# Second cross attention of a fused decoder: scores in row groups, values and key sums in column groups

## Chip, cores and metric

One Trainium2 chip, 8 cores, one launch. Each core computes 128 of the 1,024 output rows (batch 2, sequence 512) and recomputes what it needs of the layers ahead of them. The metric is the device time of the slowest core in microseconds (us).

## What is computed

Two decoder layers (attention, cross attention, mixture of experts; then delta-rule attention, cross attention, mixture of experts), with a layer norm after each. The change is in the second cross attention, which has 16 heads of 8 columns and 77 context rows:

```
Qp = query @ Wq + bq
K = _l2norm(key @ Wk + bk);  V = value @ Wv + bv;  Q = _l2norm(Qp)
scores = einsum('bhqd,bhkd->bhqk', Q, K) * HEAD_DIM ** -0.5     # 16 heads of 8
attn = softmax(scores);  out = einsum('bhqk,bhkd->bhqd', attn, V) @ Wo + bo
x = out + Qp                                                    # then a layer norm
```

## The kernel before, in words

Every engine has its program written out by hand, in order, with named semaphores between them. PE is TensorE, ACT ScalarE, DVE VectorE, POOL GpSimd. After the delta-rule attention a core has one tile of 128 queries, and the second cross attention is one chain over that tile.

**Layout.** The 16 heads times 77 context rows are laid end to end: `EP` = 1,232 (head, key) pairs, in `EK` = 10 chunks of 128. `e_kT` holds for each pair a column of 128 feature rows, which is zero except in the 8 rows of its own head; so one chunk of scores is one 128x128 product of `e_kT` with the turned queries `e_q`. A chunk touches two or three heads. `e_vb` holds for each pair a row with the 8 value columns of its head (others zeroed by the table `vmask`), and 16 further columns with a one for its head: the product of the exponentials with `e_vb` gives 128 columns of values and 16 sums.

**Made early.** `e_kv` (keys and values) comes beside the first mixture of experts, with a memset of 16 columns of ones in `e_keys` (L1140). Later, in the delta-rule attention, PE spreads the values over the chunks (L1675, four groups `VG` of 3, 3, 3 and 1 chunks, two PSUM banks in turn, so that the third and fourth group wait for ScalarE's copies of the first and second, L712). 19 dummy matmuls (`keep_warm(W[8])`, L1395) follow in PE's order, then the triangular solves (L1690). GpSimd masks the values (L484) and then splits expert weights (L489).

**The chain of the tile.** PE multiplies by Wq (L1872); ScalarE squares and sums (L790); DVE and GpSimd make the root (L865, L430); DVE scales (L1329), adds `e_bo` to the unscaled queries for the residual (L1330) and adds a row to `res` (L1331). PE turns the scaled queries (L1875), ScalarE copies them (L792, `e_q`). PE makes ten score products into banks 3, 4, 5 (L1879), which tell ScalarE after four, eight and ten chunks; ScalarE's exponentials (L796) follow in three instructions. PE starts the output sum with the residual (L1885, identity times `pre`, bank 2), then ten products of the exponentials, as weights, with `e_vb`, summed in bank 6 (L1892). DVE takes the reciprocal of the 16 sums (L1334) and multiplies (L1335) into `e_o`; PE turns that (L1895), ScalarE copies it (L800, `e_oT`), PE multiplies by Wo on top of the residual (L1897). DVE's layer norm begins with L1341. 17 and 3 dummy matmuls (L1395) stand around the turn to the last mixture of experts (L1389), whose first product is L1919.

An f32 product stands in the trace as two weight loads (PEld) and two matmul records (PE): L1879 has 20 of each for 10 products.

Of the kernel before, what the change touches and what calls it, by code (L numbers as in the profile page):

```python
# [11 lines left out]
ALU = mybir.AluOpType  # L12
ACT = mybir.ActivationFunctionType
# [9 lines left out]
P = 128  # L23
B, S, D = 2, 512, 128
HT = S // P
OT = HT - 1
CTX, CD = 77, 96
# [21 lines left out]
EH = 16  # L49
EP = EH * CTX  # L50
EK = (EP + P - 1) // P
# [42 lines left out]
def program(nc, a):  # L94
    ctx = ExitStack()
    with ctx:
        def sb(name, shape, dt=FP):
            return ctx.enter_context(nc.sbuf_tensor(name, shape, dt))
# [4 lines left out]
        ps = ctx.enter_context(nc.psum_tensor("ps", [P, 8, 512], FP))  # L103


        ident = sb("ident", [P, P])
        tabs = sb("tabs", [P, TTOT])
        cols = sb("cols", [P, len(COLS)])
        valid = sb("valid", [P, HT])
        rows = sb("rows", [P, RTOT])  # L110
        spread = sb("spread", [CTX, EK * P])
# [16 lines left out]
        we = sb("we", [P, 2, 128])  # L128
        wekv = sb("wekv", [CD, 256])

        def tab(n):
            return tabs[:, TOFF[n][0]:TOFF[n][0] + TOFF[n][1]]

        def row(n):
            return rows[:, ROFF[n][0]:ROFF[n][0] + ROFF[n][1]]
# [8 lines left out]
        pre = sb("pre", [P, HT, D])  # L144
        bn6 = sb("bn6", [P, B * HT, 6])
        bn2 = sb("bn2", [P, B * HT, 2])
        rt = sb("rt", [P, 3, 64])
# [35 lines left out]
        cut = Carve(arena, 0, ARENA)  # L183
# [5 lines left out]
        cut = Carve(arena, 0, ARENA)  # L189
# [12 lines left out]
        cut = Carve(arena, FROOM, ARENA)  # L202
        hp = cut(2 * 2 * C0 * 512 // 2).bitcast(F16).rearrange("p (a s c n) -> p a s c n", a=2, s=2, n=512)

        cut = Carve(arena, FROOM, ARENA)
# [17 lines left out]
        cut = Carve(arena, max(b_end, FROOM + 4096), ARENA - FSLOTS * FW)  # L223
# [2 lines left out]

        cut = Carve(cwf, 0, NE * 2 * F0)
        d_m, d_X = cut(NC, GK), cut(NM, 2 * CH)
        e_kT, e_vb, e_pT = cut(EK * P), cut(EK, 144), cut(EK, P)
        e_qs, e_q, e_o, e_oT = cut(D), cut(P), cut(D), cut(P)  # L230

        INV_A, INV_X, INV_T = (wx, 2048), (wx, 3072), (cwf, NE * 2 * F0 - 256)
        assert cut.at <= INV_T[1]
# [4 lines left out]
        d_g = flat[:, 0:HT * GH * 96].rearrange("p (t n) -> p t n", t=HT)  # L238
        d_L = flat[:, 2048:2048 + 2 * NM * CH].rearrange("p (m j) -> p m j", j=2 * CH)
        d_oT = wx[:, 3 * S + P:3 * S + 3 * P].rearrange("p (w n) -> p w n", w=2)  # L240
        e_kv = sb("e_kv", [CTX, 272])
        e_k1 = sb("e_k1", [P, CTX])
        e_sq = sb("e_sq", [CTX, 128])
        VG = [(k, min(k + 3, EK)) for k in range(0, EK, 3)]

        FS = 4
        f_hid = flat[:, 0:FS * C1 * P].rearrange("p (a c n) -> p a c n", a=FS, c=C1)
# [7 lines left out]
        def s(name):  # L255
            if name not in sems:
                sems[name] = sem(name)
            return sems[name]
# [31 lines left out]
        def need(eng, *names):  # L290
            for n in names:
                if n in LATER_NAMES:

                    eng.wait_ge(s("in_later"), 16 * len(LATER))
                elif n in BEHIND_NAMES:
                    eng.wait_ge(s("in_behind"), 16 * len(BEHIND))
                else:
                    eng.wait_ge(s("in_" + n), 16)
# [118 lines left out]
        def _(pool):  # L417
# [63 lines left out]
            vm = tab("vmask").rearrange("p (k n) -> p k n", k=EK)  # L481
            for n, (k0, k1) in enumerate(VG):
                pool.wait_ge(s("e_side"), n + 2)
                nc.gpsimd.tensor_tensor(e_vb[:, k0:k1, :], e_vb[:, k0:k1, :], vm[:, k0:k1, :],  # L484
                                        ALU.mult).then_inc(s("e_vb"), 1)
            def f_low_part(e):

# [20 lines left out]
        def _(act):  # L508
# [48 lines left out]
            for g in range(2):  # L557
                act.wait_ge(s("b_fold_ps"), B_FOLD["k"] + g + 1)
                for k in range(2):
                    q = slice(XD * k, XD * k + XD)  # L560
                    ins = nc.scalar.activation(
                        b_kT[q, 4 * g:4 * g + 4, k, :],
                        ps[q, 6 + g, 0:4 * CTX].rearrange("p (c n) -> p c n", c=4), ACT.Copy)
# [6 lines left out]
            for g in range(2):  # L570
                act.wait_ge(s("b_fold_ps"), B_FOLD["vT"] + g + 1)
                for k in range(2):
                    q = slice(XD * k, XD * k + XD)
                    ins = nc.scalar.activation(
                        b_vT.rearrange("p (c n) -> p c n", n=XZ)[q, 4 * g:4 * g + 4, CTX * k:CTX * k + CTX],
                        ps[q, (4, 7)[g], 0:4 * CTX].rearrange("p (c n) -> p c n", c=4), ACT.Copy)
# [133 lines left out]
            for n, (k0, k1) in enumerate(VG):  # L710
                act.wait_ge(s("e_side_ps"), n + 2)
                nc.scalar.activation(e_vb[:, k0:k1, :],  # L712
                                     ps[:, 4 + n % 2, 0:144 * (k1 - k0)].rearrange("p (k n) -> p k n", n=144),
                                     ACT.Copy).then_inc(s("e_side"), 1)


# [2 lines left out]
            for t in range(HT):  # L719
                for h in range(GH):  # L720
                    ins = nc.scalar.activation(d_r[:, t, h, 0:GV], d_v[:, t, h, :], ACT.Copy,
                                               scale=k_root[:, GH * t + h:GH * t + h + 1])
# [67 lines left out]
            nc.scalar.activation(z[:, 0, :], ps[:, 1, 0:P], ACT.Square, accum_out=rt[:, 0, 48:49]).then_inc(s("e_qsq"), 1)  # L790
            act.wait_ge(s("e_q_ps"), 1)
            nc.scalar.activation(e_q, ps[:, 2, 0:P], ACT.Copy).then_inc(s("e_q"), 1)  # L792
            for k in range(0, EK, 4):
                w = min(4, EK - k)
                act.wait_ge(s("e_sc"), k // 4 + 1)
                nc.scalar.activation(e_pT[:, k:k + w, :].rearrange("p k n -> p (k n)"), ps[:, 3 + k // 4, 0:P * w],  # L796
                                     ACT.Exp).then_inc(s("e_exp"), 1)
            table(ACT.Silu)
            act.wait_ge(s("e_oT_ps"), 1)
            nc.scalar.activation(e_oT, ps[:, 7, 0:P], ACT.Copy).then_inc(s("e_oT"), 1)  # L800


            split_x(1, P, f_xs)
# [24 lines left out]
        def _(dve):  # L828
            done = [0]

            def link(ins, between=None):

                done[0] += 1
                ins.then_inc(s("dve_chain"), 1)
                at = done[0]
                if between:
                    between()
                dve.wait_ge(s("dve_chain"), at)
# [298 lines left out]

            def e_keys():
                o = ROFF["e_bk"][0]
                nc.vector.memset(e_kv[:, 256:272], 1.0)  # L1140
                dve.wait_ge(s("e_kv_ps"), 1)
                link(nc.vector.tensor_tensor(e_kv[:, 0:256], ps[0:CTX, 7, 0:256], rows[0:CTX, o:o + 256], ALU.add))
                link(nc.vector.scalar_tensor_tensor(e_sq[:, :], e_kv[:, 0:128], 1.0, e_kv[:, 0:128], ALU.mult, ALU.mult,
                                                    accum_out=K_SQ))
                nc.vector.tensor_scalar(K_SQ, K_SQ, 1e-24, None, ALU.max).then_inc(s("v_ready"), 1)  # L1145
                roots[0] += 1
# [81 lines left out]
            for sz in (2, 4, 8):  # L1228
                g, step = HB // (2 * sz), 2 * sz * (CH + 1)
                parts = 2 if sz == 8 else 1  # L1230
                w = sz // parts
# [88 lines left out]
            for h in range(GH):  # L1320
# [8 lines left out]
            nc.vector.tensor_scalar(e_qs, qp, yy, (D // EH) ** -0.5, ALU.mult, ALU.mult).then_inc(s("e_qs"), 1)  # L1329
            nc.vector.tensor_tensor(pre[:, OT, :], qp, row("e_bo"), ALU.add).then_inc(s("e_base"), 1)  # L1330
            link(nc.vector.tensor_tensor(res[:, OT, :], res[:, OT, :], row("e_b"), ALU.add))  # L1331
            dve.wait_ge(s("e_pv"), 1)
            den = rt[:, 0, 16:32]
            link(nc.vector.reciprocal(den, ps[:, 6, 128:144]))  # L1334
            nc.vector.tensor_tensor(e_o.rearrange("p (h d) -> p h d", h=EH),  # L1335
                                    ps[:, 6, 0:128].rearrange("p (h d) -> p h d", h=EH),
                                    den.unsqueeze(2).to_broadcast([P, EH, D // EH]), ALU.mult).then_inc(s("e_o"), 1)
            dve.wait_ge(s("e_y"), 1)

            y = ps[:, 2, 256:384]  # L1340
            link(nc.vector.bn_stats(bn6[:, OT, :], y))  # L1341
            means(OT, HT)
            nc.vector.scalar_tensor_tensor(z[:, OT, :], y, bn2[:, OT, 0:1], row("e_g"), ALU.subtract, ALU.mult)
# [38 lines left out]
        def _(pe):  # L1382
# [287 lines left out]
            for n, (k0, k1) in enumerate(VG):  # L1670
                if n >= 2:

                    pe.wait_ge(s("e_side"), n)
                for k in range(k0, k1):
                    ins = mm(ps[:, 4 + n % 2, 144 * (k - k0):144 * (k - k0) + 144],  # L1675
                             spread[:, 128 * k:128 * k + 128], e_kv[:, 128:272], start=True, stop=True)
                ins.then_inc(s("e_side_ps"), 1)


# [195 lines left out]
            nc.tensor.transpose(ps[:, 2, 0:P], e_qs, ident[:, :]).then_inc(s("e_q_ps"), 1)  # L1875
            pe.wait_ge(s("e_kT"), 1)
            pe.wait_ge(s("e_q"), 1)
            for k in range(EK):
                ins = mm(ps[:, 3 + k // 4, 128 * (k % 4):128 * (k % 4) + 128], e_kT[:, 128 * k:128 * k + 128], e_q,  # L1879
                         start=True, stop=True)  # L1880
                if k % 4 == 3 or k == EK - 1:
                    ins.then_inc(s("e_sc"), 1)

            pe.wait_ge(s("e_base"), 1)
            mm(ps[:, 2, 256:384], ident[:, :], pre[:, OT, :], start=True, stop=False)  # L1885
            pe.wait_ge(s("e_vb"), len(VG))
            for k in range(EK):
                if k % 4 == 0:

                    pe.wait_ge(s("e_exp"), k // 4 + 1)  # L1890
                w = min(128, EP - 128 * k)
                ins = mm(ps[:, 6, 0:144], e_pT[0:w, k, :], e_vb[0:w, k, :], start=(k == 0), stop=(k == EK - 1))  # L1892
            ins.then_inc(s("e_pv"), 1)
            pe.wait_ge(s("e_o"), 1)
            nc.tensor.transpose(ps[:, 7, 0:P], e_o, ident[:, :]).then_inc(s("e_oT_ps"), 1)  # L1895
            pe.wait_ge(s("e_oT"), 1)
            mm(ps[:, 2, 256:384], e_oT, we[:, 1, :], start=False, stop=True).then_inc(s("e_y"), 1)  # L1897


            keep_warm(W[14], 6)  # L1900
# [130 lines left out]
```

## Time and profile before

| | us |
|---|---|
| median of 3 runs | 203.61 (203.58 to 203.91) |
| the profiled execution, whole | 204.94 |
| its span on the slowest core, core 0 | 202.7 |
| spans of all cores | 200.4 to 202.7 |
| PE busy, core 0 | 187.2 (92%) |
| DVE busy / ACT busy / POOL busy | 137.7 / 132.9 / 53.0 |

The profile is of one execution; its span runs from the first to the last instruction of a core, and 2.24 us of the whole time lie around it. A line like L1879 is a line of the kernel. Busy times of PE include dummy matmuls, which keep its clock up.

### The profile page before, as it was taken

Reading aid. Unit: us, or ns where it says so; the run is one execution under the profiler, and the core shown is the slowest. Engines: PE = TensorE matmul, PEld = TensorE weight load, DVE = VectorE, ACT = ScalarE, POOL = GpSimd, SP = SyncE. Lnnn points to the kernel's source line nnn. Section 1 sums busy time; section 2 is a strip of 40 time slices with the busy share of each in tenths; the row PEclk is TensorE's granted clock in tenths of the full one; section 3 lists DMA queues with packets and bytes.
Section 4 is the critical chain, followed back from the end, with each engine's and each line's share of the span. In section 5 each row is a group of like instructions: output and inputs, shape, how many; then the busy total and the mean of one; then the engine's idle time right before and its main releaser. Section 6 shows DMA issues by size and latency. Waiting matters only on the chain.

```text
span 202.7 us, 5354 instructions; the slowest of 8 cores (200.4 to 202.7 us)
## 1 busy us (share of the span) xinstructions
PE 187.2 (92%) x2173; PEld 134.1 (66%) x2173; DVE 137.7 (68%) x402; ACT 132.9 (66%) x295; POOL 53.0 (26%) x52
## 2 busy tenths in 40 slices
PE   7999999798599999999999999889999998899891
PEld 2437967587495567677777865674987545749791
DVE  1915969769746489799999988897522355146974
ACT  2035969998821599998999997667354851506460
POOL 8400002243330000000041030420699535023371
PEclk9999999999969999999999999988999999999999
DMA  4999989303120000303039410000000000000000
GB/s 116 231 330 361 235 301 305 101 0 116 31 85 3 0 0 3 118 3 115 5 124 247 158 57 0 3 5 0 3 3 6 3 3 0 0 0 5 0 5 13
DMA packets 7376, 15.69 MB, mean 77 GB/s; under 512 B 1955, under 2 KB 4235, under 8 KB 7256
## 3 DMA queue, kind: packets, MB, share of 16 engines
q1 hardware_dynamic: 7352, 15.35, 25.2%
q8 instruction: 17, 0.28, 0.6%
q14 instruction: 7, 0.06, 0.1%
HBM read 15.28 MB, written 0.07 MB: 76 GB/s over the span
## 4 chain that ended last, share of the span: by engine, by line
PE 74%; DVE 14%; ACT 5%; issue 3%; POOL 2%; POOLq 0%; DVEq 0%; ACTq 0%
PE ps L1592 12%; PE ps L1579 12%; PE ps L1395 11%; PE ps L1690 5%; PE ps L1534 4%; PE ps L1490 3%; PE ps L1389 2%; PE ps L1498 2%; PE ps L1462 2%; PE ps L1675 2%; PE ps L1919 2%; PE ps L1767 1%; PE ps L1879 1%; PE ps L1892 1%; DVE hid L1363 1%
## 5 line engine op out<-in xcount | busy, mean ns | idle before, releaser
L1395 PE MATMUL ps<-warm 128*128 128x512 f16 (+1 forms) x171 | 43.0, 396 | 1.2 <-DVE warm L1024 1.2
L1395 PEld LDWEIGHTS ps<-warm 128*128 128x128 f16 x171 | 17.1, 104 | 19.3 <-issue 4.3
L1592 PEld LDWEIGHTS ps<-cwf,arena 128*128 128x128 f16 x432 | 24.8, 98 | 1.9
L649 ACT ACTIVATE hid<-ps,fb 128x512 f32<-128x512 f32 x36 | 24.0, 689 | 2.3 <-PE ps L1579 2.2
L1592 PE MATMUL ps<-cwf,arena 128*128 128x128 f16 x432 | 25.4, 219 | 0.0
L430 POOL TENSOR_TENSOR rt<-rt,minus_half 128x1 f32<-128x1 f32 (+2 forms) x9 | 8.6, 950 | 64.1 <-DVE rt L1145 46.5
L1128 DVE SCALAR_TENSOR_TENSOR arena<-hid,arena 128x512 f16<-128x512 f32 x36 | 23.2, 686 | 2.9 <-ACT arena L654 2.9
L1579 PE MATMUL ps<-arena,cwf 128*128 128x512 f16 x108 | 24.8, 379 | 0.0
L654 ACT ACTIVATE arena<-hid 128x512 f16<-128x512 f32 x36 | 21.8, 636 | 0.0
L436 POOL TENSOR_TENSOR arena<-arena,sm 128x616 f32<-128x616 f32 x8 | 9.7, 1216 | 39.7 <-DVE sm L1093 39.7
L1579 PEld LDWEIGHTS ps<-arena,cwf 128*128 128x128 f16 x108 | 10.3, 99 | 11.2
L600 ACT ACTIVATE arena<-ps,sm 128x77 f32<-128x77 f32 x64 | 15.0, 394 | 0.5 <-DVE sm L1086 0.5
L1534 PE MATMUL ps<-arena 128*128 128x128 f32 (+1 forms) x80 | 10.7, 287 | 2.4 <-DVE arena L1082 2.4
L1117 DVE SCALAR_TENSOR_TENSOR pre<-ps,comb,pre 128x128 f32<-128x128 f32 x40 | 11.7, 344 | 1.2 <-PE ps L1592 0.8
L489 POOL TENSOR_TENSOR arena<-arena 128x1152 f16<-128x1152 f32 x5 | 11.8, 2373 | 2.2 <-ACT arena L536 2.2
L1534 PEld LDWEIGHTS ps<-arena 128*128 128x128 f32 (+1 forms) x80 | 10.2, 201 | 3.1 <-DVE arena L1082 2.8
L1919 PE MATMUL ps<-hid,arena 128*128 128x128 f16 x162 | 10.5, 219 | 0.9 <-DVE hid L1363 0.9
L1490 PE MATMUL ps<-arena,xT 128*128 128x308 f32 x32 | 10.6, 421 | 0.0
L1919 PEld LDWEIGHTS ps<-hid,arena 128*128 128x128 f16 x162 | 9.4, 98 | 1.5 <-DVE hid L1363 1.2
L529 ACT ACTIVATE arena<-arena 128x1152 f16<-128x1152 f32 x9 | 10.4, 1155 | 0.0
L1086 DVE TENSOR_REDUCE sm<-ps 128x8 f32<-128x616 f32 x8 | 6.4, 796 | 5.3 <-PE ps L1490 5.2
L503 POOL TENSOR_TENSOR hid<-hid 128x384 f16<-128x384 f32 x8 | 7.2, 913 | 8.9 <-ACT hid L810 8.9
(292 smaller groups left out, 352.1 us busy)
## 6 DMA issues: line engine op xcount, KB each, us to landing
arena<-in_fw SPq DMA_DIRECT2D x9, 576.0 KB, 3.9
arena<-in_cw SPq DMA_DIRECT2D x5, 512.0 KB, 19.6
hid<-in_cw SPq DMA_DIRECT2D x4, 512.0 KB, 10.2
wx<-in_wxkv SPq DMA_DIRECT2D x1, 768.0 KB, 7.5
tabs<-in_tabs SPq DMA_DIRECT2D x1, 764.0 KB, 18.9
wx<-in_wxq SPq DMA_DIRECT2D x1, 512.0 KB, 8.5
wx<-in_wxo SPq DMA_DIRECT2D x1, 512.0 KB, 8.8
rows<-in_rows SPq DMA_DIRECT2D x1, 452.0 KB, 16.8
```

What stands on the lines that cost most here:

```text
L489: nc.gpsimd.tensor_tensor(fw[:, 1, e, :], f_stage[:, e % FSLOTS, :], fw[:, 0, e, :], ALU.subtract).then_inc(s("f_split_pool"), 1)
L600: ins = nc.scalar.activation(unit(u)[:, j, :], score_ps(u)[:, j // UC, j % UC, :], ACT.Exp, bias=per_head(u, B_MAX)[:, j:j + 1])
L649: nc.scalar.activation(hid[:, g % 2, c, :], ps[:, c, :], ACT.Gelu_apprx_tanh, bias=fb1[:, g, c:c + 1], scale=1.0 / (XS * WS)).then_inc(s(" ...
L654: nc.scalar.activation(hp[:, g % 2, 0, c - 1, :], hid[:, g % 2, c - 1, :], ACT.Copy, scale=HS).then_inc(s("c_high"), 1)
L1117: ins = nc.vector.scalar_tensor_tensor(pre[:, t, :], y, by, pre[:, t, :], ALU.mult, ALU.add)
L1128: nc.vector.scalar_tensor_tensor(hp[:, g % 2, 1, c, :], hid[:, g % 2, c, :], HS, hp[:, g % 2, 0, c, :], ALU.mult, ALU.subtract).then_inc(s ...
L1395: mm(ps[:, bank, at:at + w], warm[:, 0:128], warm[:, 0:w], start=start, stop=True, skip_group_check=not start)
L1490: ins = mm(ps[:, bank, 0:UC * CTX], xT[:, 128 * t:128 * t + 128], b_z[:, o:o + UC * CTX], start=False, stop=True, skip_group_check=True)
L1534: ins = mm(ps[:, Y_BANK[t], 0:128], b_pT[0:w, k, :], b_vo[0:w, k, :], start=(k == 0), stop=(k == XK - 1))
L1579: ins = mm(ps[:, c, :], cw[:, p, g, 128 * c:128 * c + 128], xs[:, q, :], start=(i == 0), stop=(i == 2))
L1592: ins = mm(ps[:, 4 + g % 2, 128 * t:128 * t + 128], hp[:, g % 2, p, c, 128 * t:128 * t + 128], cw[:, q, g, F0 + D * c:F0 + D * c + D], sta ...
L1919: ins = mm(ps[:, 2 + 2 * (g % 2) + up, P * c:P * c + P], fw[:, p, g, o:o + P], f_xs[:, q, :], start=(i == 0 and c == 0), stop=(i == 2), sk ...
```

## The change

Four things, all in the second cross attention:

- The scores of a chunk are made with only the 32, 64 or 128 feature rows that its heads lie in. Chunks 0, 3, 5, 8 need 32 rows each, of four different row groups of the array, and go first, into banks 3 to 6. Then 1, 6, 9 (32 rows), 2, 7 (64 rows) and 4 (128 rows), into banks 0 to 2. Two exponentials in place of three: four chunks, then six. The second part of the scores waits for `e_base` (L1330) besides.
- The roles of values and exponentials are swapped: 32 columns of the masked values are the weights, the exponentials move, and the result lands already turned (features on partitions), a group of 32 columns of the array for a group of 32 features. Each of the four groups has three or four chunks that touch it, 13 products in all. The softmax sums come from 13 more such products with `vmask` itself as weights, so that each feature has its own copy of the sum: a 128x128 tile in bank 3.
- DVE takes the reciprocal of that whole tile when the sums are there, and one multiply makes `e_oT` directly. The turn of `e_o` on PE and ScalarE's copy go away. The residual product moves behind the value products, and the output to bank 4.
- The 16 columns of ones go away: `e_vb` is 128 wide instead of 144 and `e_kv` 256 instead of 272, in the spreading products, the copies and the masking. The table `vmask` keeps its 144 columns.

```diff
+        E_PLACE = {0: (3, 0), 3: (4, 0), 5: (5, 0), 8: (6, 0), 1: (0, 0), 6: (1, 0), 9: (2, 0), 2: (0, 1), 7: (1, 1), 4: (2, 1)}
+        E_POS = {k: n for n, k in enumerate((0, 3, 5, 8, 1, 2, 6, 7, 9, 4))}
...
-                nc.gpsimd.tensor_tensor(e_vb[:, k0:k1, :], e_vb[:, k0:k1, :], vm[:, k0:k1, :],
+                nc.gpsimd.tensor_tensor(e_vb[:, k0:k1, :], e_vb[:, k0:k1, :], vm[:, k0:k1, 0:P],
...
-                                     ps[:, 4 + n % 2, 0:144 * (k1 - k0)].rearrange("p (k n) -> p k n", n=144),
+                                     ps[:, 4 + n % 2, 0:P * (k1 - k0)].rearrange("p (k n) -> p k n", n=P),
...
-            for k in range(0, EK, 4):
-                w = min(4, EK - k)
-                act.wait_ge(s("e_sc"), k // 4 + 1)
-                nc.scalar.activation(e_pT[:, k:k + w, :].rearrange("p k n -> p (k n)"), ps[:, 3 + k // 4, 0:P * w],
-                                     ACT.Exp).then_inc(s("e_exp"), 1)
+            act.wait_ge(s("e_sc"), 1)
+            nc.scalar.activation(e_pT[:, 0:4, :], ps[:, 3:7, 0:P], ACT.Exp).then_inc(s("e_exp"), 1)
+            act.wait_ge(s("e_sc"), 2)
+            nc.scalar.activation(e_pT[:, 4:EK, :].rearrange("p (b k) n -> p b (k n)", b=3), ps[:, 0:3, 0:2 * P],
+                                 ACT.Exp).then_inc(s("e_exp"), 1)
             table(ACT.Silu)
-            act.wait_ge(s("e_oT_ps"), 1)
-            nc.scalar.activation(e_oT, ps[:, 7, 0:P], ACT.Copy).then_inc(s("e_oT"), 1)
...
+            dve.wait_ge(s("e_sum"), 1)
+            link(nc.vector.reciprocal(e_den, ps[:, 3, 0:P]))
             dve.wait_ge(s("e_pv"), 1)
-            den = rt[:, 0, 16:32]
-            link(nc.vector.reciprocal(den, ps[:, 6, 128:144]))
-            nc.vector.tensor_tensor(e_o.rearrange("p (h d) -> p h d", h=EH),
-                                    ps[:, 6, 0:128].rearrange("p (h d) -> p h d", h=EH),
-                                    den.unsqueeze(2).to_broadcast([P, EH, D // EH]), ALU.mult).then_inc(s("e_o"), 1)
+            nc.vector.tensor_tensor(e_oT, ps[:, 7, 0:P], e_den, ALU.mult).then_inc(s("e_oT"), 1)
             dve.wait_ge(s("e_y"), 1)
-            y = ps[:, 2, 256:384]
+            y = ps[:, 4, 0:P]
...
-                    ins = mm(ps[:, 4 + n % 2, 144 * (k - k0):144 * (k - k0) + 144],
-                             spread[:, 128 * k:128 * k + 128], e_kv[:, 128:272], start=True, stop=True)
+                    ins = mm(ps[:, 4 + n % 2, P * (k - k0):P * (k - k0) + P],
+                             spread[:, 128 * k:128 * k + 128], e_kv[:, 128:256], start=True, stop=True)
...
-            for k in range(EK):
-                ins = mm(ps[:, 3 + k // 4, 128 * (k % 4):128 * (k % 4) + 128], e_kT[:, 128 * k:128 * k + 128], e_q,
-                         start=True, stop=True)
-                if k % 4 == 3 or k == EK - 1:
-                    ins.then_inc(s("e_sc"), 1)
-
+            def e_scores(k, rows, size):
+                bank, at = E_PLACE[k]
+                q = slice(rows, rows + size)
+                return mm(ps[:, bank, P * at:P * at + P], e_kT[q, P * k:P * k + P], e_q[q, :], start=True, stop=True,
+                          tile_position=(rows, 0))
+
+            for g, k in enumerate((0, 3, 5, 8)):
+                ins = e_scores(k, 32 * g, 32)
+            ins.then_inc(s("e_sc"), 1)
             pe.wait_ge(s("e_base"), 1)
-            mm(ps[:, 2, 256:384], ident[:, :], pre[:, OT, :], start=True, stop=False)
+            e_scores(1, 0, 32)
+            e_scores(6, 64, 32)
+            e_scores(9, 96, 32)
+            e_scores(2, 0, 64)
+            e_scores(7, 64, 64)
+            e_scores(4, 0, 128).then_inc(s("e_sc"), 1)
+
             pe.wait_ge(s("e_vb"), len(VG))
-            for k in range(EK):
-                if k % 4 == 0:
-
-                    pe.wait_ge(s("e_exp"), k // 4 + 1)
-                w = min(128, EP - 128 * k)
-                ins = mm(ps[:, 6, 0:144], e_pT[0:w, k, :], e_vb[0:w, k, :], start=(k == 0), stop=(k == EK - 1))
-            ins.then_inc(s("e_pv"), 1)
-            pe.wait_ge(s("e_o"), 1)
-            nc.tensor.transpose(ps[:, 7, 0:P], e_o, ident[:, :]).then_inc(s("e_oT_ps"), 1)
+            need(pe, "tabs")
+            masks = tab("vmask").rearrange("p (k n) -> p k n", k=EK)
+
+            def by_groups(out, values, parts, start, stop=False):
+
+                for g, k in parts:
+                    q = slice(32 * g, 32 * g + 32)
+                    ins = mm(out[q, :], values[:, k, q], e_pT[:, E_POS[k], :], start=start, stop=stop,
+                             tile_position=(0, 32 * g), skip_group_check=True)
+                return ins
+
+            FIRST, SECOND, THIRD = ((0, 0), (1, 3), (2, 5), (3, 8)), ((2, 4), (0, 1), (1, 2), (2, 6), (3, 7)), (
+                (0, 2), (1, 4), (2, 7), (3, 9))
+            sums, values = ps[:, 3, 0:P], ps[:, 7, 0:P]
+            pe.wait_ge(s("e_exp"), 1)
+            by_groups(sums, masks, FIRST, True)
+            by_groups(values, e_vb, FIRST, True)
+            pe.wait_ge(s("e_exp"), 2)
+            by_groups(sums, masks, SECOND, False)
+            by_groups(sums, masks, THIRD, False, True).then_inc(s("e_sum"), 1)
+            by_groups(values, e_vb, SECOND, False)
+            by_groups(values, e_vb, THIRD, False, True).then_inc(s("e_pv"), 1)
+            mm(ps[:, 4, 0:P], ident[:, :], pre[:, OT, :], start=True, stop=False)
             pe.wait_ge(s("e_oT"), 1)
-            mm(ps[:, 2, 256:384], e_oT, we[:, 1, :], start=False, stop=True).then_inc(s("e_y"), 1)
+            mm(ps[:, 4, 0:P], e_oT, we[:, 1, :], start=False, stop=True).then_inc(s("e_y"), 1)
```

## Rows read from the trace of the kernel before

**Rows 1.** The page, chain that ended last: shares of the span by engine.

```profile
PE 74%; DVE 14%; ACT 5%; issue 3%; POOL 2%; POOLq 0%; DVEq 0%; ACTq 0%
```

**Rows 2.** The view of all cores: span and mean granted TensorE clock.

```profile
core 0: 202.7 us, clock 0.983
core 1: 201.1 us, clock 0.991
core 2: 201.6 us, clock 0.989
```

**Rows 3.** Stretches of core 0: length, busy by engine, granted clock, DMA share, GB/s.

```profile
136.00:138.00 2.00, 2.00 (x7) 0.81 (x7) 1.90 (x7) 1.98 (x8) 0.00 (x0) 0.50 0.00 0
...
171.00:176.00 5.00, 4.96 (x42) 4.96 (x42) 1.29 (x1) 2.95 (x5) 1.15 (x1) 1.00 0.00 0
```

**Rows 4.** Core 0, chain of waits, 170 to 182 us: start, length, what.

```profile
170.62 0.29 ACT cwf L792
...
171.04 2.47 PE ps L1879 x20
173.51 0.22 PE ps L1885 x2
173.73 2.47 PE ps L1892 x20
...
176.29 0.27 DVE rt L1334
...
176.58 0.30 DVE cwf L1335
...
176.93 0.34 PE ps L1895
...
177.30 0.29 ACT cwf L800
...
177.63 0.50 PE ps L1897 x2
...
178.15 0.31 DVE bn L1341
```

**Rows 5.** Core 0, timeline, 170 to 175 us: start, length, engine, line, instruction.

```profile
170.31 1.98 DVE L1331 TENSOR_TENSOR res<-res,rows 128x128 f32<-128x128 f32 x1
...
172.20 0.60 ACT L796 ACTIVATE cwf<-ps 128x512 f32<-128x512 f32 x1 [1.31 <-PE ps L1879]
...
173.99 1.28 ACT L540 ACT_TABLE_LOAD   x1
```

**Rows 6.** Core 0, timeline of PE and its loads, 163.2 to 164.1 us.

```profile
163.25 0.71 PE L1860 MATMUL ps<-wdo,wx 64*128 64x128 f32 x8
...
163.69 0.28 PE L1860 MATMUL ps<-wdo,wx 64*128 64x128 f32 x2
...
163.89 0.30 PEld L1868 LDWEIGHTS ps<-rows,ident 128*128 128x128 f32 x2
```

**Rows 7.** Core 0, groups by line and shape: count, busy us, mean ns.

```profile
L796 ACT ACTIVATE cwf<-ps 128x256 f32<-128x256 f32 x1 | 0.4, 378 | 0.0
...
L1645 PE MATMUL ps<-wx 32*32 32x32 f32 x128 | 1.3, 194 | 0.3 <-ACT wx L687 0.3
```

**Rows 8.** Core 0, the same view, reciprocals of two widths on DVE.

```profile
L1334 DVE RECIPROCAL rt<-ps 128x16 f32<-128x16 f32 x1 | 0.3, 258 | 4.0 <-PE ps L1892 4.0
...
L1012 DVE RECIPROCAL sm<-sm 128x1 f32<-128x1 f32 x1 | 0.2, 164 | 0.0
```

**Rows 9.** Core 0, chain of waits, spreading of the values.

```profile
133.00 3.46 PE ps L1675 x20
136.46 5.19 PE ps L1395 x19
```

**Rows 10.** Core 1, timeline of PE, the same stretch.

```profile
133.00 2.87 PE L1675 MATMUL ps<-e_kv,spread 77*128 77x144 f32 x20 [0.41 <-ACT arena L704]
135.71 4.26 PE L1395 MATMUL ps<-warm 128*128 128x512 f16 x19
```

More of the change, by code:

```diff
@@ L228, in program @@
         d_m, d_X = cut(NC, GK), cut(NM, 2 * CH)
-        e_kT, e_vb, e_pT = cut(EK * P), cut(EK, 144), cut(EK, P)
-        e_qs, e_q, e_o, e_oT = cut(D), cut(P), cut(D), cut(P)
+        e_kT, e_vb, e_pT = cut(EK * P), cut(EK, P), cut(EK, P)
+        e_qs, e_q, e_den, e_oT = cut(D), cut(P), cut(P), cut(P)
         INV_A, INV_X, INV_T = (wx, 2048), (wx, 3072), (cwf, NE * 2 * F0 - 256)
@@ L240, in program @@
         d_oT = wx[:, 3 * S + P:3 * S + 3 * P].rearrange("p (w n) -> p w n", w=2)
-        e_kv = sb("e_kv", [CTX, 272])
+        e_kv = sb("e_kv", [CTX, 256])
         e_k1 = sb("e_k1", [P, CTX])
@@ L1139, in e_keys @@
                 o = ROFF["e_bk"][0]
-                nc.vector.memset(e_kv[:, 256:272], 1.0)
                 dve.wait_ge(s("e_kv_ps"), 1)
```

## The prediction

> **What bounds the kernel now.** I read the shares of the chain first: PE ends three quarters of the chain that ended last [rows 1], so the engine to follow is PE, and the waits between PE and the others where the tile is alone. Then all cores, because one profiled execution has to be set against a median: core 0 is 1.6 us longer than core 1 and at a lower mean clock [rows 2]. The stretches say why: for some 3 us around 137 us core 0 was granted 0.50, which is 1.2 GHz, against 1.00 (2.4 GHz) in the stretch of the change [rows 3]. What that costs is seen in two rows: on core 0 the spreading of the values and the 19 dummies after it ran from 133.00 to 141.65 [rows 9], on core 1 from 133.00 to 139.97 [rows 10], 1.68 us less. The whole profiled execution (204.94) is 1.33 above the median of 203.61; with core 2 as slowest core, 201.6 [rows 2] plus the 2.24 around the span is 203.84. So the median is that of executions without this fall, and I take the gain off the median.
>
> Last, the chain of waits from 170 to 182 us [rows 4]. It is one line with no slack: from 171.04 to 176.2 PE alone (20 score records, 2 for the residual, 20 for values), then the tail of two DVE instructions, a turn, a copy on ACT, the last product, and at 178.15 the layer norm. So between ACT's copy of the queries and the layer norm lie 7.1 us, all on the path. The exponentials lie beside PE's records [rows 5].
>
> **The unit of the sum.** A full record takes 2.47/20 = 0.12 us [rows 4], a slot. A product in f32 is two slots. Where products of different row groups follow each other they share slots: eight records of 64 rows by 128 columns lasted 0.71 us [rows 6], that is four slots of pairs (0.48) and 0.23 of start and run-out. For column groups the nearest row is L1645, 32x32 tiles, one row group, four column groups in turn: 128 records in 1.3 us, of which the last alone is 0.19, so (1.3 - 0.19)/127 = 8.7 ns each [rows 7], 35 ns for four of 32 columns. Four times as many columns would make 140 ns, or 0.12 by the full record; so four column groups do run side by side. That row uses only 32 rows of the array at a time, the new products 128; this is the weakest step. A burst of n slots thus lasts 0.12n + 0.23, and its reader starts 0.03 later. Test on a known one: eight score records, 8 x 0.12 + 0.26 = 1.22; ACT started 172.20 - 171.04 = 1.16 after [rows 4, 5].
>
> **Scores.** Chunks 0, 3, 5, 8 are two slots of four instead of eight slots: their exponential may start at 171.04 + 0.24 + 0.26 = 171.54 and, with 512 columns as before [rows 5], ends at 172.14. The wait for `e_base` comes next in PE's queue with all the other scores behind it; it is costed at nothing, as DVE wrote it before it began L1331 at 170.31 [rows 5]. L1331 itself ends at 172.3, before DVE is wanted again. Then 1, 6, 9 (two slots), 2 and 7 (two), 4 (two): eight slots in all. Each change of tile shape costs something: after the last 64-row record (163.69) the first full load starts only at 163.89 [rows 6], and its product needs that load; I charge 0.2 for each of the two changes (between 0 and 0.3). Second exponential: 171.04 + 0.96 + 0.40 + 0.26 = 172.66. It has 768 columns; 256 took 0.378 and 512 took 0.60 [rows 5, 7], 0.87 ns per column, so 0.82: it ends at 173.48. Two exponentials in place of three save nothing by themselves; the second is now the wait of PE.
>
> **Values and sums.** The first eight products (four slots) start after another change, at about 172.6, and are through by 173.1, beside the second exponential. From 173.48 + 0.05 PE runs nine products of sums: group 2 has three of them, so six slots, 0.72; DVE starts the reciprocal at 173.53 + 0.72 + 0.26 = 174.51. Before, it was 16 columns in 0.258; one column took 0.164 [rows 8], 6.3 ns per column, so 128 cost 0.258 + 112 x 0.0063 = 0.96, to 175.47. This is the hidden price of the change: an ordinary DVE instruction of this width is 0.30 (L1335) [rows 4]. The nine products of values end at 173.53 + 1.44 + 0.26 = 175.23, so the reciprocal ends last, by 0.24. Bounds for it: 0.30, if width costs as little as in L1335, and 1.2.
>
> The Trainium skill, in VectorE: DVE Perf Modes, "First, the fixed hardware budget", says that Reciprocal is an iterative divide with a repeat count of 8. Taken as eight times the 1 ns of a plain column, an estimate from that page, it would be 1.2 us and the time 201.9; no row here has a wide reciprocal.
>
> **Tail.** The multiply (0.30 [rows 4], 0.02 ahead of it) ends at 175.79. The turn (0.34) and ACT's copy (0.29) with their hand-overs, 176.88 to 177.58, are gone. From `e_oT` to the layer norm it was 178.15 - 177.58 = 0.57, the same now: 176.36. The residual product, moved behind the values, costs a change and two slots, 175.2 to 175.65, under reciprocal and multiply; without that cover, 0.2. The sum: 178.15 - 176.36 = 1.79 us. ACT's table load (1.28 [rows 5]) now begins at 173.5 before ACT's next work, which follows the layer norm.
>
> **The spreading.** Twenty records have 128 moving columns instead of 144. On core 0 that is PE-bound until its dummies are through, since the 19 dummies follow in order [rows 9]. Per record 16 columns at 1 ns (0.12 for 128) bound the saving by 0.016 us, 0.3 in all, and from below by 0, if loads of 128 columns set the pace. Two waits for ACT's copies shrink a little too. I take 0.15, in the middle because neither row is nearer. The memset of ones on DVE and GpSimd's shorter masking are costed at nothing: PE leads there, and the masked values are needed only after 173. No DMA changes. The layer norm, the roots on GpSimd and the last experts all hang on 178.15 and move with it, the 17 dummies too; what GpSimd and ACT prepare for the experts is done before.
>
> The sum is 1.79 + 0.15 = 1.94: 203.61 - 1.94 = 201.7 us.
>
> **Rivals.** *Four column groups don't overlap.* The slower side. If the 26 products run one after another, two slots each: 8 from 172.6 are 1.92, 18 more are 4.32, to 178.84; with 0.26, 0.30, 0.02 and 0.57 the layer norm starts at 179.99, 1.84 later than now, less 0.15: 205.3. It decides below about 1.4 groups at once: 6.24/w from 172.6 plus 1.15 reaches 178.15 + 0.15 at w = 1.38. Against it: L1645 [rows 7]. For it: nothing in 128 rows is shown. Chance 0.05.
>
> *Two at once.* 52 slots become 26, 3.12 us from 172.6, layer norm at 176.87: gain 1.28 + 0.15, 202.2. Chance 0.1.
>
> The Trainium skill, in TensorE: Matmul & The Clock Gate, "Measured speedup vs the span model", gives 2.38 for three column tiles, an estimate of 0.8 of the full overlap; by it the sums end about 0.2 later and the time is 201.9. The four-group pitch of L1645 agrees better with the full overlap.
>
> *The clock falls.* PE has less work in the stretch, and on core 0 it did fall to 0.50 once [rows 3]. One such fall costs about 1.7 [rows 9, 10]: 203.3, hardly a difference. Against it: clock 1.00 all through this stretch and its gaps [rows 3]. Chance 0.08.
>
> *It gains more.* A reciprocal of 0.30 leaves the values last (176.12), and changes of shape that cost nothing take off another 0.4: 178.15 - 175.72 + 0.3 = 2.7, 200.9. Chance 0.1.
>
> **The numbers.** Forecast 201.7 with chance 0.67; its own range 201.2 to 202.1. Range for 8 in 10: from 200.9 (more gain) to 202.5 (two at once, with a share of the other bounds). About 0.2%, 0.4 us, is what a measurement of this kernel can tell from no change: faster 0.89 (the forecast, more gain, two at once, and 0.02 of the clock's case), same 0.05 (most of the clock's case), slower 0.06 (no overlap, and 0.01 of the clock's).
>
> **What would show it.** Right: first exponential 0.5 us after the first score record; the second at 1.6 us; a reciprocal near 0.96 that ends after the values; the sum's 18 records within 1 us; 5.3 us from the first score record to the layer norm's first instruction instead of 7.1. Wrong: sums and values longer than 3 us together, a stretch at 0.50 after 171 us on the slowest core, or a wait of PE other than the second exponential.

## The result and the profile after

| | before | changed |
|---|---|---|
| median of 11 runs each, us | 204.17 | 203.08 (201.76 to 203.66) |
| ratio, 95% interval | | 0.993 (0.9905 to 0.9956) |
| the profiled execution, whole / span | 204.94 / 202.7 | 202.93 / 200.7 |

Faster by 0.7%, clear of the 0.2% bound. The forecast was 201.7, from a base of 203.61 that came from three runs; the measured 203.08 lies above its range of 200.9 to 202.5.

The chain of waits of the changed kernel's slowest core, core 5, answers to [rows 4]. The columns are start, length and what.

```profile
170.44 0.29 ACT cwf L795
...
170.86 1.58 PE ps L1879 x20
...
172.47 0.82 ACT cwf L799
...
173.33 0.87 PE ps L1901 x16
...
174.29 0.97 DVE cwf L1333
...
175.29 0.30 DVE cwf L1335
...
175.63 0.50 PE ps L1918 x2
...
176.16 0.31 DVE bn L1339
```

From the first score record to the layer norm it is 176.16 - 170.86 = 5.30 us, against 178.15 - 171.04 = 7.11 [rows 4]: 1.81 less, where the prediction had 1.79. PE's records no longer make an unbroken line; the line is scores, second exponential, sums, reciprocal, multiply, product. The timeline of the same core has what lies beside it:

```profile
171.42 0.60 ACT L797 ACTIVATE cwf<-ps 128x512 f32<-128x512 f32 x1 [0.70 <-PE ps L1879]
...
173.29 1.28 ACT L543 ACT_TABLE_LOAD   x1
...
173.93 0.90 PE L1901 MATMUL ps<-cwf 128*32 128x128 f32 x16
...
174.76 0.49 PE L1916 MATMUL ps<-pre,ident 128*128 128x128 f32 x2
```

The value records end at 174.83, 0.42 before the reciprocal does; the residual product hides under reciprocal and multiply. All eight cores of this execution take 5.30 us (5.29 to 5.30) for the stretch.

What the spreading gained differs by core. Core 1 answers to [rows 10]; the columns are start, length, engine, line, instruction.

```profile
132.23 2.67 PE L1673 MATMUL ps<-e_kv,spread 77*128 77x128 f32 x20 [0.41 <-ACT arena L707]
134.74 4.27 PE L1393 MATMUL ps<-warm 128*128 128x512 f16 x19
139.18 0.35 PE L1688 MATMUL ps<-arena,cwf 64*64 64x96 f32 x3 [0.18 <-DVE cwf L1271]
```

2.67 in place of 2.87, of which a new wait of 0.18 for DVE takes most on this core, since the solves now begin when DVE's scaling is ready and no longer when the dummies are through. Where PE had waited longer ahead of the spreading, 0.62 us, the whole 0.2 reaches the solves: core 2 of the kernel before (first two lines, 6.90 us from start to start) and core 3 of the changed one (last two, 6.70):

```profile
133.46 2.87 PE L1675 MATMUL ps<-e_kv,spread 77*128 77x144 f32 x20 [0.62 <-ACT arena L704]
140.36 1.87 PE L1690 MATMUL ps<-arena,cwf 64*64 64x96 f32 x40
...
133.44 2.67 PE L1673 MATMUL ps<-e_kv,spread 77*128 77x128 f32 x20 [0.62 <-ACT arena L707]
140.14 1.87 PE L1688 MATMUL ps<-arena,cwf 64*64 64x96 f32 x40
```

From PE's turn of the keys just ahead (L1667, now L1665) to the first solve, the seven cores of each profile whose clock stayed at 1.00 there took 7.65 to 7.82 us before, 7.75 on the mean, and 7.59 to 7.67 now, 7.64 on the mean: the spreading is worth 0.1 us.

So the stretches give 1.9 us, while the medians moved by 1.1 and the ratio stands for 1.4. What is missing is in the view of all cores (span, mean granted clock), against [rows 2],

```profile
core 1: 198.5 us, clock 0.991
...
core 3: 199.4 us, clock 0.987
...
core 5: 200.7 us, clock 0.979
```

and in stretches of core 5 (length; busy us of PE, PEld, DVE, ACT, POOL; granted clock; DMA share; GB/s), as in [rows 3]:

```profile
132.00:134.00 2.00, 1.71 (x13) 1.61 (x14) 1.80 (x9) 1.09 (x5) 0.54 (x2) 1.00 0.04 12
134.00:135.00 1.00, 1.00 (x8) 1.00 (x8) 0.93 (x3) 0.46 (x2) 0.00 (x0) 0.71 0.00 0
135.00:137.00 2.00, 2.00 (x7) 0.83 (x7) 1.91 (x6) 2.00 (x8) 0.00 (x0) 0.50 0.00 0
```

Core 5 has the fall to 0.50 (1.2 GHz) that core 0 had before, at the same place, in the spreading and the dummies behind it; the prediction had priced it at 1.7 us and given it a chance of 0.08. It isn't in the stretch of the change. Every execution gives the mean clock of each core. Of the 144 cores traced here, the 11 with a fall near 135 us have means up to 0.983 and the others 0.985 or more, so it can be counted over all runs. For the kernel before, pooled over the runs timed beside the experiments, and for the changed one (the runs above and two experiments); three executions of the kernel before, in which several cores had means of 0.81 to 0.88, are left out:

| | before | changed |
|---|---|---|
| cores with the fall | 86 of 712 (12%) | 76 of 280 (27%) |
| runs with it on any core | 55 of 89 | 32 of 35 |
| mean span of a core without / with it, us | 201.0 / 202.7 | 199.0 / 200.7 |
| median of the runs without / with it, us | 203.88 / 204.99 | 201.76 / 203.20 |

The mean span of a core fell by 2.0 us, with the fall or without: the 1.81 of the stretch, 0.1 of the spreading, and 0.1 that isn't accounted for. But the metric is the slowest of eight, the fall costs 1.7, and it went from a good half of the runs to nearly all.

### The profile page after: what moved, and what is told of

It is laid out like the page before. It is cut to its first block, busy times and chain, and to the rows that moved or that the text cites. A ratio compares the mean times of both kernels' runs of the same rounds, so it can differ in the third digit from the quotient of the medians.

```text
span 200.7 us, 5414 instructions; the slowest of 8 cores (198.5 to 200.7 us)
## 1 busy us (share of the span) xinstructions
PE 185.8 (93%) x2204; PEld 131.9 (66%) x2204; DVE 138.5 (69%) x401; ACT 132.6 (66%) x293; POOL 52.7 (26%) x52
## 4 chain that ended last, share of the span: by engine, by line
PE 73%; DVE 15%; ACT 5%; issue 3%; POOL 2%; POOLq 0%; DVEq 0%; ACTq 0%
PE ps L1590 12%; PE ps L1577 12%; PE ps L1393 11%; PE ps L1688 5%; PE ps L1532 4%; PE ps L1488 3%; PE ps L1387 2%; PE ps L1460 2%; PE ps L1496 2%; PE ps L1940 2%; PE ps L1673 2%; PE ps L1765 1%; DVE hid L1361 1%; DVE cwf L1068 1%; DVE sm L1093 1%
## 5 line engine op out<-in xcount | busy, mean ns | idle before, releaser
L1300 DVE TENSOR_TENSOR arena<-ps,arena 128x64 f32<-128x64 f32 x14 | 3.1, 225 | 9.9 <-PE ps L1765 9.9
```

## The experiments

Theories: **A**, the change itself makes the fall more frequent, by its narrower spreading (A1), by idle of PE ahead of the spreading, or by the attention part; **B**, chance. The times below are medians, with ratios to the kernel before on the same chip.

**The changed kernel again**, twice, with no edit.

> The changed kernel once more, for the clock. In the profiles the stretch of the change gained 1.81 us as worked out, but the fall of the granted clock to 0.50 near 135 us (about 1.7 us on the core that has it) decides which core is slowest. Theory A (the change makes that fall more frequent): of the cores' mean clocks in these runs clearly more lie at 0.983 or below than in the runs of the kernel before (in the runs timed so far 21 of 88 of the changed kernel do). Theory B (chance): the same share in both, and a gain of 1.8 to 2.0 us.

> The changed kernel once more beside the next three, for the share of cores with the fall near 135 us (21 of 88 and 28 of 96 so far). Spreading theory: above 20% again. Chance: at the rate of the kernel before, 67 of 520 so far.

Measured: 203.17 (ratio 0.9934, 0.9903 to 0.9964) with 28 of 96 cores fallen, and 203.26 (0.9944, 0.9919 to 0.9969) with 27 of 96. With the 21 of 88 of the first runs that is 27% three times; the kernel before had 26 of 232, 21 of 136, 20 of 152 and 19 of 192 beside them. B falls: were the shares equal, and the cores independent of each other, such a difference would come up less than once in a million.

**The spreading put back to 144 columns**, twice.

```diff
-        e_kT, e_vb, e_pT = cut(EK * P), cut(EK, P), cut(EK, P)
+        e_kT, e_vb, e_pT = cut(EK * P), cut(EK, 144), cut(EK, P)
...
-                    ins = mm(ps[:, 4 + n % 2, P * (k - k0):P * (k - k0) + P],
-                             spread[:, 128 * k:128 * k + 128], e_kv[:, 128:256], start=True, stop=True)
+                    ins = mm(ps[:, 4 + n % 2, 144 * (k - k0):144 * (k - k0) + 144],
+                             spread[:, 128 * k:128 * k + 128], e_kv[:, 128:272], start=True, stop=True)
```

> The changed kernel with the 144-column spreading of the values, their copies and masking put back. If the narrower spreading at 132 to 135 us makes the fall frequent (A1), falls go back to the rate of the kernel before and the median is lower than that of e1_after_again, near 201.9 to 202.3; if it does not (B), the fall stays as frequent as in e1_after_again and the time is 0.1 to 0.2 us above it.

> e2_wide_spread again (12 of 96 there). Spreading theory: with 144 columns 10 to 15% of the cores fall, as in the kernel before. Rival (the attention part raises it): over 20%.

Measured: 202.97 (0.9917, 0.9885 to 0.9949) with 12 of 96, and 202.68 (0.9930, 0.9908 to 0.9952) with 9 of 64. Together 13%, the rate of the kernel before, and told from 27% at about 1 in 2,000 (the cores again taken as independent). The medians did not sink to the 201.9 to 202.3 that I expected, since 12 of these 20 runs still have the fall on some core. Runs without the fall have a median of 202.22, 0.46 above the changed kernel's 201.76 (three runs only). The median of all runs, 202.79, is not above the changed kernel's 203.18, and the intervals overlap: what the 144 columns cost comes back in fewer falls.

**Only the spreading narrowed**, in the kernel before, twice; GpSimd writes the 16 columns.

```diff
-                nc.gpsimd.tensor_tensor(e_vb[:, k0:k1, :], e_vb[:, k0:k1, :], vm[:, k0:k1, :],
+                nc.gpsimd.tensor_tensor(e_vb[:, k0:k1, 0:P], e_vb[:, k0:k1, 0:P], vm[:, k0:k1, 0:P],
                                         ALU.mult).then_inc(s("e_vb"), 1)
+            nc.gpsimd.tensor_tensor(e_vb[:, :, P:144], vm[:, :, P:144], vm[:, :, P:144],
+                                    ALU.mult).then_inc(s("e_vb"), 1)
...
-                             spread[:, 128 * k:128 * k + 128], e_kv[:, 128:272], start=True, stop=True)
+                             spread[:, 128 * k:128 * k + 128], e_kv[:, 128:256], start=True, stop=True)
```

> The kernel before with only the 128-column spreading (the 16 columns of head masks are written by GpSimd). By A1: more falls than the kernel before, median 204.5 to 205. By B: 0.15 us faster than the kernel before, falls as there.

> e3_narrow_only again (17 of 96 there, not to be told from 13%). Spreading theory: over 20% of the cores. Rival (the narrow spreading does nothing by itself): 10 to 15%.

Measured: 204.93 (1.001, 0.9981 to 1.0039) with 17 of 96, and 204.76 (1.0018, 0.9991 to 1.0046) with 24 of 96. Together 21%, above 12% at about 1 in 600 and not told from 27%; the first run alone could not tell. So the narrow spreading by itself raises the share, and its time is not told from that of the kernel before. Without the fall its runs took 203.64 (three only) against 203.88, so a small gain is likely lost to the clock. Whether the attention part adds the rest, between 21 and 27%, stays open. A1 stands by these counts; what in the narrower products brings the fall they don't show.

**Dummies in the wait ahead of the spreading.** PE idles 0.41 us there for ScalarE's L707 (row of core 1 above).

```diff
                 s("e_side_ps"), 1)
+            keep_warm(3, 6)
             pe.wait_ge(s("d_vsilu"), 1)
```

> The changed kernel with three more dummy matmuls where PE waits for ScalarE ahead of the spreading (L1665 to L1673, 0.4 us idle). If the idle there brings the fall, it is gone: median 201.8 to 202.0. If not, as e1_after_again, or 0.1 to 0.3 slower because the dummies delay the spreading.

> e4_fill_gap once more, for the count of falls: 1 of 48 cores there. Idle theory: again under 5%, median 201.8 to 202.2. Chance: falls as in e1_after_again (28 of 96).

Measured: 202.08 (0.9893, 0.9835 to 0.9950), one core of 48 with a mean below 0.983 (0.971); then 202.26 (0.9871, 0.9834 to 0.9908), 0 of 48.

The same three dummies in the kernel before:

> The kernel before with the three dummies of e4_fill_gap and nothing else. Idle theory: the fall near 135 us is not of the change but of the wait ahead of the spreading, so here too it nearly goes (26 of 232 cores before) and the median sinks from 204.65 to about 203.9. Rival: only the changed kernel profits, and this one stays at 204.6.

Measured: 204.11 (0.9965, 0.9939 to 0.9991), 0 of 96 cores. The dummies take the fall away in both kernels, and the pair is the fair comparison, since only one core of its 192 has the fall: 204.11 to 202.2 (the middle of the twelve runs of the two above), 1.9 us.

The three taken off the 19 behind the spreading (`W[8]` from 19 to 16):

> The changed kernel with the same three dummies, taken off the 19 behind the spreading. If the place counts (PE busy ahead of the spreading), falls stay rare, median 201.8 to 202.1. If the number of dummies counts, falls are as frequent as in e1_after_again and the median is near 203.2.

Measured: 201.89 (0.9851, 0.9817 to 0.9884), 0 of 48. Their place counts, not the number of all dummies. Two dummies, then one, on top of the 19:

> The changed kernel with two dummies in place of three. The wait is 0.4 to 0.6 us and a dummy takes 0.22, so two should cover most of it: falls rare, median 201.7 to 202.0. If falls come back (over 10% of the cores), the fall depends finely on the load ahead of it.

> The changed kernel with one dummy ahead of the spreading (three: 1 of 96 cores, two: 0 of 48). If the load there sets the share by degrees, one dummy leaves some falls, 3 to 15%, and a median of 202.1 to 202.8; if any work there is enough, none and about 202.0.

Measured: 201.99 (0.9855, 0.9823 to 0.9888) and 201.75 (0.9877, 0.9853 to 0.9902), 0 of 48 each. One is enough. The timeline of PE in that last kernel, core 2:

```profile
132.29 0.29 PE L1665 MATMUL ps<-ident,e_kv 77*128 77x77 f32 x1
132.41 0.38 PE L1393 MATMUL ps<-warm 128*128 128x512 f16 x1
133.20 2.67 PE L1674 MATMUL ps<-e_kv,spread 77*128 77x128 f32 x20 [0.41 <-ACT arena L707]
135.71 4.27 PE L1393 MATMUL ps<-warm 128*128 128x512 f16 x19
```

PE still waits 0.41 us after it, as long as core 5 of the changed kernel did ahead of its fall:

```profile
132.29 3.06 PE L1673 MATMUL ps<-e_kv,spread 77*128 77x128 f32 x20 [0.41 <-ACT arena L707]
```

So the length of the wait alone does not decide, and the idle theory is shown only so far as that work in this wait takes the fall away; how it does is open. My expectation of some falls by degrees was wrong. This kernel, the changed one with one dummy matmul, beats both, 1.2% faster than before where the change alone gave 0.6 to 0.7; the versions with two dummies, or with three moved, can't be told from it.

The last four runs take the stretch apart. All have the three dummies, and what counts is the time from the first score record to the layer norm in their chains, 7.11 before and 5.30 changed.

**Only scores in row groups and two exponentials**; products with 144 columns, turn and copy as before, in the order of the exponentials.

> The kernel before with the three dummies, and of the change only the scores in row groups and the two exponentials; values, turn and copy as before, in the order of the exponentials. From the first score record to the layer norm, before 7.11 us and in the changed kernel 5.30: by my sum PE's first eight value records run beside the second exponential and the other twelve after it, 171.0 + 2.5 + 12 x 0.12 + 0.2 and the old tail of 1.9, so 6.0 us: row groups alone are worth 1.1. Rival (the gain is in the values): above 6.8.

```profile
170.30 1.57 PE ps L1885 x20
171.86 0.22 PE ps L1899 x2
172.09 2.47 PE ps L1906 x20
...
176.51 0.31 DVE bn L1344
```

Measured: 6.21 us, 203.32. 0.90 gained, not 1.1: PE runs the residual and twenty value records without a stop, so the second exponential is hidden and PE is the bound as before; I had counted a wait and no residual.

**Only values and sums in column groups**, with the full scores and three exponentials, and the 26 products in another order to follow them.

> The changed kernel with the three dummies and the full scores and three exponentials of the kernel before (columns groups, sums and the missing turn kept). The last exponential ended at 173.97 with PE at 171.04, 2.93 after; then two to four slots of sums, the reciprocal of 0.96 and the tail: 5.9 to 6.3 us from the first score record to the layer norm. Rival (no gain without the row groups): 7.0 or more.

```profile
170.12 2.47 PE ps L1878 x20
172.59 1.72 PE ps L1904 x35
...
174.41 0.97 DVE cwf L1333
...
176.27 0.31 DVE bn L1339
```

Measured: 6.15 us, 202.88. 0.96 gained, as expected. The two halves sum to 1.86, together they gave 1.81: they add.

**A reciprocal of 16 columns.** The output is not divided by its sums.

```diff
-            link(nc.vector.reciprocal(e_den, ps[:, 3, 0:P]))
+            link(nc.vector.reciprocal(e_den[:, 0:16], ps[:, 3, 0:16]))
             dve.wait_ge(s("e_pv"), 1)
-            nc.vector.tensor_tensor(e_oT, ps[:, 7, 0:P], e_den, ALU.mult).then_inc(s("e_oT"), 1)
+            nc.vector.tensor_tensor(e_oT, ps[:, 7, 0:P], row("e_g"), ALU.mult).then_inc(s("e_oT"), 1)
```

> The changed kernel with the three dummies; the reciprocal takes 16 of the 128 columns and the multiply takes another 128-column operand in place of the reciprocals, so the softmax is not divided by its sums. My reading: the reciprocal ends 0.4 after the value products, so the stretch becomes 4.85 to 4.95 us (5.30 less 0.4). Rival (values last anyway): 5.2 to 5.3.

```profile
169.80 1.58 PE ps L1880 x20
171.41 0.82 ACT cwf L799
172.27 1.53 PE ps L1902 x34
173.89 0.30 DVE cwf L1335
...
174.76 0.31 DVE bn L1339
```

(The lines between are hand-overs of 0.02 to 0.04.) Measured: 174.76 - 169.80 = 4.96 us, just above the expected 4.85 to 4.95, and 201.55 in two runs. The wide reciprocal costs 0.34 on the path; with a narrow one the values end last.

**All 26 products in one column group**, 96 of 128 rows of sums and values left out.

```diff
-                    ins = mm(out[q, :], values[:, k, q], e_pT[:, E_POS[k], :], start=start, stop=stop,
-                             tile_position=(0, 32 * g), skip_group_check=True)
+                    ins = mm(out[0:32, :], values[:, k, q], e_pT[:, E_POS[k], :], start=start, stop=stop,
+                             tile_position=(0, 0), skip_group_check=True)
```

> The changed kernel with the three dummies, all 26 products with 32 columns put into one column group, so nothing of them overlaps; 96 of the 128 rows of sums and values are left out. Overlap theory: the products take two slots of 0.11 to 0.12 each, 18 of them 4.0 to 4.3 us after the second exponential, and the stretch grows from 5.30 to 8.2 to 9.0 us, slower than the kernel before. Rival (short weight loads and not the overlap make them fast): under 6.5.

```profile
171.62 5.79 PE ps L1902 x52
177.41 0.42 PE ps L1917 x2
...
177.86 0.50 PE ps L1919 x2
...
178.39 0.31 DVE bn L1339
```

Measured: scores began at 170.05, so 8.34 us, and 205.07 (1.003, 0.9999 to 1.006): 0.96 above the kernel before with the three dummies. 52 records in 5.79 are 0.111 each. The gain of the column groups is their overlap, and without it the change loses, as the rival said (205.3).

## Why the prediction was off

- **The part that failed** is in the first paragraph, and in the rival *The clock falls*. The base of 203.61 was taken as the kernel's time because three runs and core 2's span agreed with it; it is the time of runs without the fall, which are 34 of 89, and the usual time is 204.65. The rival then got 0.08, argued from the stretch of the change, which is not where it happens. It should have been asked of the spreading, which the prediction itself costed at a gain: the fall stood there in [rows 3, 9], one core of eight in one execution, and with eight cores a share of one in eight is most of the runs. Its time, 203.3, is what runs with the fall take (203.20); that agreement is one of price, since the reason given for the rival, less work of PE in the stretch of the change, is not what happened. In numbers, the pooled median of the changed kernel, 203.18, is 1.5 above the forecast: 1.0 is the base (204.65 for 203.61), 0.5 the falls that the change added.
- **The spreading**, costed at +0.15: PE gained 0.20, of which between 0 and 0.2 reaches the solves by core, 0.1 on the mean, so the size was near; but in the median of all runs it is worth nothing, by the added falls. The prediction gave it no term for the clock.
- **The sum of the stretch**: 1.79 forecast, 1.81 measured. First exponential 0.50 after the first score record, measured 0.56; second 1.62, measured 1.61; reciprocal's start 3.47, measured 3.43, its length 0.96, measured 0.96; the values' end 4.19, measured 3.97. Of the 0.2 by which the values were early a slot of 0.111 (one column group, above) in place of 0.12 makes 0.1; the rest is not accounted for.
- **The weakest step**, four column groups at once over 128 rows from a row with 32: held. The two rivals without it are refuted, and the price of the slower one was right within 0.3.
- **More gain** needed a reciprocal of 0.30; it is 0.96. The changes of tile shape weren't tried apart: the 20 score records lasted 1.58 where eight slots of 0.111 and 0.23 make 1.12, so by this estimate the two changes cost 0.46 together, against 0.4 charged.
- **The total without falls**: 203.61 - 1.94 = 201.7 forecast, 201.76 measured (three runs), 1.9 between the two kernels with three dummies.

On the pages: for the reciprocal, the estimate from the Trainium skill, VectorE: DVE Perf Modes, "First, the fixed hardware budget", was 1.2 us and the trace has 0.96, 7.5 ns per column. The line through the two narrow rows (6.3 ns per further column, [rows 8]) was right. For column tiles, the Trainium skill, TensorE: Matmul & The Clock Gate, "Measured speedup vs the span model", gives 2.38 for three, with 512 moving columns; here, with 128 columns in f32, the nine products of sums took, start to reader, 174.29 - 173.33 = 0.96 us, 0.70 without start and run-out, where one after another they take 18 x 0.111 = 2.0: a factor of 2.9, of at most 3 in that order (nine products in three turns). The measurement decides.

## What to carry to other kernels

Before a base and a range are set, look at every core of the profiled execution for a stretch with a lower granted clock and ask in how many runs one core of eight would have it; where the metric is the slowest core, a share of 12% of the cores already sets the median. Then look for what the change does there, however far that is from its own stretch, and try a dummy matmul in a wait of PE ahead of it: here it took the ratio from 0.994 to 0.988. Small products with f32 operands gained nearly their full factor by column groups here, and by row groups too but for some 0.2 us at each change of tile shape; a swap of weights and moving operand saves a turn and a copy, at the price of a reciprocal as wide as the tile, 7.5 ns per column.

## What was not expected of the hardware

- One dummy matmul (19 of them last 4.27 us), with up to 0.41 us of wait still behind it, took the share of cores with the fall from 76 of 280 to 0 of 48; with two or three, added or moved, it was 1 of 192, and 0 of 96 in the kernel before. Ahead of the 11 falls in the traces PE had waited 0.3 to 0.6 us for ScalarE and then ran f32 products of 77 rows, and so had cores that did not fall. Why 128 columns in place of 144 in those products about double the share wasn't settled; the records' pitch and the waits for ScalarE's copies change together.
- Nothing else moved with it: the stretch of the change takes 5.30 us on core 5, with the fall, and on the seven cores without it.
